# Splitting the index work of a gated depool and FFN kernel into two groups of four batches, and moving three small steps between engines

**Profile.** The page is one execution under the profiler, slowest core; times in us unless marked ns, Lnnn a source line. Parts: engine busy times, 40 slices in busy tenths (PEclk is TensorE's granted clock), DMA queues, the critical chain, the costliest instruction groups (busy, mean ns, idle before and its releaser), DMA issues.

```text
span 94.3 us, 1864 instructions
## 1 busy us (share of the span) xinstructions
PE 81.1 (86%) x598; PEld 71.8 (76%) x598; DVE 80.8 (86%) x170; ACT 53.8 (57%) x139; POOL 72.0 (76%) x69
## 2 busy tenths in 40 slices
PE   4971889973959999999997999899889999899950
PEld 1441777753859799989986998799779999798840
DVE  1489897999989979997999799979997994999960
ACT  0796608677969773965666466746674435313300
POOL 6216563699899999999998989898989975864500
PEclk9999958999999999999999999999999999999998
DMA  1999999999980085049020203020203022021153
GB/s 24 379 368 364 403 402 413 398 413 402 407 327 14 3 335 221 7 83 361 2 111 3 111 0 118 0 111 0 111 7 111 3 111 111 0 111 75 57 203 127
DMA packets 6827, 16.05 MB, mean 170 GB/s; under 512 B 896, under 2 KB 1408, under 8 KB 6816
## 3 DMA queue, kind: packets, MB, share of 16 engines
q1 hardware_dynamic: 6384, 15.44, 43.4%
q10 hardware_dynamic: 432, 0.47, 1.7%
HBM read 11.71 MB, written 4.19 MB: 169 GB/s over the span
## 4 chain that ended last, share of the span: by engine, by line
PE 47%; DVE 36%; issue 9%; POOL 2%; ACT 1%; DVEq 1%
PE a_ps L738 14%; PE b_ps L789 9%; DVE x_sb L430 8%; DVE u_sb L464 7%; PE dp_ps L798 5%; PE g_ps L776 5%; PE t_ps L764 4%; DVE bn L408 4%; DVE x1t_lo L434 3%; DVE pick L472 3%; PE b_ps L728 3%; DVE out_sb L454 3%; PE plug_ps L806 2%; PE plug_ps L807 2%; DVE hot_lo L504 2%
## 5 line engine op out<-in xcount | busy, mean ns | idle before, releaser
L673 POOL TENSOR_TENSOR xt_lo<-in_sb,xt_hi 128x512 fp32r<-128x512 f32 x16 | 21.5, 1346 | 7.4 <-ACT xt_hi L302 7.4
L668 POOL TENSOR_TENSOR out_sb<-x_sb,second_sb 128x512 f32<-128x512 f32 x16 | 21.4, 1336 | 3.0 <-DVE x_sb L430 3.0
L327 ACT CAST x1t_hi<-t_ps 128x512 fp32r<-128x512 f32 x16 | 9.4, 587 | 19.2 <-PE t_ps L764 19.2
L678 POOL TENSOR_TENSOR t_sb<-t_sb,in_sb 128x512 f32<-128x512 f32 x15 | 19.7, 1313 | 0.0
L738 PE MATMUL a_ps<-w_hi,xt_hi 128*128 128x256 f32 x60 | 18.9, 315 | 0.0
L789 PE MATMUL b_ps<-w_hi,x1t_hi 128*128 128x256 f32 x62 | 17.6, 284 | 0.0
L789 PE MATMUL b_ps<-w_lo,x1t_hi 128*128 128x256 f32 x62 | 17.5, 282 | 0.0
L789 PE MATMUL b_ps<-w_hi,x1t_lo 128*128 128x256 f32 x62 | 17.5, 282 | 0.0
L738 PE MATMUL a_ps<-w_lo,xt_hi 128*128 128x256 f32 x60 | 16.9, 281 | 0.0
L738 PE MATMUL a_ps<-w_hi,xt_lo 128*128 128x256 f32 x60 | 16.8, 281 | 0.0
L430 DVE TENSOR_TENSOR x_sb<-g_ps,t_sb 128x512 f32<-128x512 f32 x16 | 11.0, 685 | 5.4 <-PE g_ps L776 5.4
(11 more groups left out here) (117 smaller groups left out, 175.2 us busy)
## 6 DMA issues: line engine op xcount, KB each, us to landing
in_sb<-in_x SPq DMA_DIRECT2D x16, 512.0 KB, 8.6
out_x<-out_sb SPq DMA_DIRECT2D x15, 256.0 KB, 2.0
ctx_sb<-in_ctx SPq DMA_DIRECT2D x8, 256.0 KB, 6.2
second_sb<-in_second SPq DMA_DIRECT2D x1, 384.0 KB, 6.5
first_sb<-in_first ACTq DMA_DIRECT2D x1, 258.0 KB, 2.9
gb_sb<-in_gain_bias SPq DMA_DIRECT2D x1, 256.0 KB, 5.2
out_x<-out_sb SPq DMA_DIRECT2D x2, 128.0 KB, 2.1
con<-in_consts ACTq DMA_DIRECT2D x1, 131.0 KB, 4.3
```

Of the source, the lines that this page charges most:

```text
L327: A.copy(x1t_hi[:, i % 2], t2_ps[:]).then_inc(s["hi2"], 1)
L668: G.tensor_tensor(out_sb[:, i], x1_sb[:, i % 3], b2_b.unsqueeze(1).to_broadcast([P, 2, D]), ALU.add).then_inc(s["x1b_done"], 1)
L673: G.tensor_tensor(xt_lo[:, i % XR], xt_sb[:, i], xt_hi[:, i % XR].bitcast(F32), ALU.subtract).then_inc(s["xt_lo_done"], 1)
L678: G.tensor_tensor(t_sb[:, i % TR], t_sb[:, i % TR], x_sb[:, i], ALU.add).then_inc(s["tx_done"], 1)
```

**Timings so far.**

| what | value |
|---|---|
| median of 3 runs | 96.73 us (96.29 to 98.09) |
| the profiled execution's own time | 96.15 us |
| its span | 94.3 us |
| PE busy | 81.1 us (86%) |
| DVE busy | 80.8 us (86%) |
| POOL busy | 72.0 us (76%) |
| ACT busy | 53.8 us (57%) |
| chain that ended last | PE 47%, DVE 36%, "issue" 9%, POOL 2% |

**Task.**

```python
h = rmsnorm(layernorm(x), g_res) @ W_in + b_in
h_patch = rmsnorm(ctx, g_init)[..., :256]                     # 1024 patches per batch
bidx = cumsum(patch_lens, axis=1) - 1
boundary_mask = zeros((bsz, 512)).at[arange(bsz)[:, None], bidx].set(1)
depool = scan(s[t] = a * s[t-1] + c * h_patch[t])             # a, c constants
plug = clip(cumsum(boundary_mask, axis=1) - 1, 0, plen - 1)
x = x + tanh(g_xattn) * (depool[batch, plug] + h)
y = layernorm(x)
x = x + tanh(g_ffn) * (y @ W.T + b + (y @ V_r) @ C.T)
```

**Patch.**

- The index work is split by groups of four batches. Group 0 is made before the loop. The one-hot codes of group 1 are made by VectorE at the end of step i = 1, TensorE counts them in step 2 ahead of `attend(4)`, and VectorE makes the boundaries, running sums and expanded rows at the end of step 2. The total and the flag follow in steps 4 to 6. The counts move to free columns of the bank `dp_ps`.
- `scale_ctx` leaves VectorE: GpSimd multiplies ctx by the gain (`gain_ctx`), ScalarE scales the product.
- The low patch rows leave GpSimd: VectorE subtracts from PSUM (`dp_low`), and ScalarE's second copy `dp_f` goes away.
- The gate is put into the decay constants by GpSimd instead of into gain and bias by ScalarE. The first residual, its transposes and its split stand earlier in the order, GpSimd starts the first low part only after the codes of group 0, and the order of the start of ScalarE and TensorE changes.

```diff
-            def dp_parts(b):
+            def scale_ctx(b):
+                if b == 0:
+                    wait(act, "ctx_r", 1)
+                else:
+                    wait(act, "s1_done", ready1(b))
+                wait(act, "cg_done", b + 1)
+                wait(act, "dp_mm", b)
+                A.activation(u_sb[:], cg_sb[:, b % 2, :], ACT.Copy, scale=s1[:, b, TPB:TPB + 1]).then_inc(s["u_done"], 1)
+            def dp_high(b):
                 wait(act, "dp_mm", b + 1)
                 wait(act, "g_done", 2 * b - 2)
-                wait(act, "dpl_done", b)
                 A.copy(dp_hi[:, b % 2, :], dp_ps[:, 0:D]).then_inc(s["dph_done"], 1)
-                A.copy(dp_f[:], dp_ps[:, 0:D]).then_inc(s["dpf_done"], 1)
...
                 if i % 2 == 1 and b + 1 < B:
-                    dp_parts(b + 1)
+                    dp_high(b + 1)
...
                 if i + 2 < H:
                     scale(i + 2)
+                if i % 2 == 0 and b + 1 < B:
+                    scale_ctx(b + 1)
...
+            def dp_low(b):
+                wait(dve, "dph_done", b + 1)
+                V.tensor_tensor(dp_lo[:, b % 2, :], dp_ps[:, 0:D], dp_hi[:, b % 2, :].bitcast(F32), ALU.subtract
+                                ).then_inc(s["dpl_done"], 1)
...
+            def one_hots(n):
+                for hot, part, width in ((hot_hi, bhi, HI), (hot_lo, blo, LO)):
+                    last = V.tensor_tensor(
+                        hot[:, n],
+                        part[:].rearrange("p (c b) -> p c b", b=B)[:, :, 4 * n:4 * n + 4].unsqueeze(2).to_broadcast([P, PT, width, 4]),
+                        iota_hi[:, 0:width, :].unsqueeze(1).to_broadcast([P, PT, width, 4]), ALU.is_equal)
+                last.then_inc(s["hots"], 1)
+            def boundaries(n):
+                dve.wait_ge(s["counted"], n + 1)
+                V.scalar_tensor_tensor(out=bound[:, n], in0=count_ps, scalar=1.0, in1=block_mask, op0=ALU.min,
+                                       op1=ALU.mult).then_inc(s["bounds"], 1)
+                dve.wait_ge(s["bounds"], n + 1)
+                V.tensor_reduce(bound_own[:, n], bound[:, n].rearrange("p (b l) -> p l b", b=4), AX.X, ALU.max
+                                ).then_inc(s["own"], 1)
+                dve.wait_ge(s["own"], n + 1)
+                V.tensor_tensor_scan(inrow[:, n], reset_lo[:, 0:LO], bound_own[:, n], 0.0, ALU.mult, ALU.add
+                                     ).then_inc(s["inrow"], 1)
+                dve.wait_ge(s["inrow"], n + 1)
+                V.tensor_tensor(rows_below[:, n], less, inrow[:, n, LO - 1:LO].to_broadcast([P, HI]), ALU.mult)
+                V.tensor_tensor(
+                    own_rows[:, n], same.unsqueeze(1).unsqueeze(3).to_broadcast([P, TPB, HI, LO // TPB]),
+                    inrow[:, n].rearrange("p (a j) -> p j a", j=TPB).unsqueeze(2).to_broadcast([P, TPB, HI, LO // TPB]),
+                    ALU.mult).then_inc(s["expanded"], 1)
+            one_hots(0)
...
             V.reciprocal(s1[:, 0, TPB:TPB + 1], std1[:, 0, TPB:TPB + 1]).then_inc(s["ctx_r"], 1)
-            dve.wait_ge(s["gb_scaled"], 1)
-            scale_ctx(0)
+            dve.wait_ge(s["msk_in"], 16)
+            boundaries(0)
...
             sums1(0)
             make_pick(0)
+            dp_low(0)
             recip1_half(0)
...
+            residual(0)
             sums1(1)
-            residual(0)
+            sums2(0)
             recip1_half(1)
...
+            low2(0)
             sums1(2)
-            sums2(0)
             sums1(3)
+            recip2(0)
             dve.wait_ge(s["w2_mean"], 1)
             for k in range(KB):
                 last = V.tensor_tensor(w2_f[:, k, :], w2_g[:, k, :], mean2_ps, ALU.subtract)
             last.then_inc(s["w2_ready"], 1)
             recip1(1)
-            scale_ctx(1)
-            dve.wait_ge(s["totals"], 1)
-            V.tensor_scalar(beyond[:], total_ps, float(P), None, ALU.is_gt).then_inc(s["flag_in"], 1)
-            own_part(1).then_inc(s["expanded"], 1)
-            sums1(4)
             for i in range(1, H + 2):
                 b = i // 2
-                if i <= H:
+                if 1 < i <= H:
                     low2(i - 1)
+                if i == 1:
+                    sums1(4)
                 if i + 4 < H:
                     sums1(i + 4)
                 if i < H:
                     residual(i)
-                if i == 1:
-                    dve.wait_ge(s["flag_mm"], 1)
-                    V.tensor_copy(flag[:], flag_ps).then_inc(s["flag_set"], 1)
-                if i <= H:
+                if 1 < i <= H:
                     recip2(i - 1)
-                if i % 2 == 0 and b + 1 < B:
-                    scale_ctx(b + 1)
+                if i % 2 == 1 and b + 1 < B:
+                    dp_low(b + 1)
                 if i < H:
                     sums2(i)
...
+                if i == 1:
+                    one_hots(1)
+                if i == 2:
+                    boundaries(1)
+                if i == 4:
+                    dve.wait_ge(s["totals"], 1)
+                    V.tensor_scalar(beyond[:], total_ps, float(P), None, ALU.is_gt).then_inc(s["flag_in"], 1)
+                if i == 6:
+                    dve.wait_ge(s["flag_mm"], 1)
+                    V.tensor_copy(flag[:], flag_ps).then_inc(s["flag_set"], 1)
...
+            def gain_ctx(b):
+                pool.wait_ge(ctx_in[b], 16)
+                wait(pool, "u_done", b - 1)
+                G.tensor_tensor(cg_sb[:, b % 2, :], ctx_sb[:, b % 4, 0:D], ginit_b, ALU.mult).then_inc(s["cg_done"], 1)
...
+            pool.wait_ge(s["hots"], 1)
             low1(0)
+            pool.wait_ge(s["gb_in"], 16)
+            gain_ctx(0)
...
-                if i % 2 == 1 and b + 1 < B:
-                    dp_low(b + 1)
+                if i % 2 == 1 and b + 2 < B:
+                    gain_ctx(b + 2)
...
+            count(0)
+            keep_warm(2)
             pe.wait_ge(s["w1_hi_ready"], 1)
-            attend_first()
...
+            attend_first(True)
             pe.wait_ge(s["c_gated"], 1)
             for k in range(KB):
                 last = T.matmul(corr_ps[:, k, :], v_sb[:, k * P:(k + 1) * P], c_g[:], start=True, stop=True)
             last.then_inc(s["w2_corr"], 1)
-            attend(2)
+            gather(0)
+            attend(1)
...
-            T.matmul(flag_ps, beyond[:, 1:2], one[:], start=False, stop=True).then_inc(s["flag_mm"], 1)
-            pe.wait_ge(s["ident_made"], 2)
+            attend(2)
             for i in range(1, H + 2):
                 b = i // 2
                 if i == 2:
                     pe.wait_ge(s["w2_split"], 1)
-                    pe.wait_ge(s["flag_set"], 1)
-                if i <= H:
+                if 1 < i <= H:
                     transpose2(i - 1)
+                if i == 2:
+                    wait(pe, "dpl_done", 2)
+                    count(1)
+                if i == 3:
+                    wait(pe, "bounds", 2)
+                if i == 4:
+                    wait(pe, "dpl_done", 3)
+                    wait(pe, "inrow", 2)
+                    T.matmul(total_ps, batch_same, inrow[:, :, LO - 1], start=True, stop=True).then_inc(s["totals"], 1)
+                if i == 5:
+                    wait(pe, "flag_in", 1)
+                if i == 6:
+                    wait(pe, "dpl_done", 4)
+                    T.matmul(flag_ps, beyond[:, 0:1], one[:], start=True, stop=False)
+                    T.matmul(flag_ps, beyond[:, 1:2], one[:], start=False, stop=True).then_inc(s["flag_mm"], 1)
+                if i == 7:
+                    wait(pe, "flag_set", 1)
                 if i % 2 == 1 and b + 1 < B:
                     decay(b + 1)
```

More of the change, by code:

```diff
@@ L105, in build_gated_depool_ffn @@
         iota_hi = sb("iota_hi", [P, HI, 4], BF16)
-        hot_hi = sb("hot_hi", [P, 2 * PT, HI, 4], BF16)
-        hot_lo = sb("hot_lo", [P, 2 * PT, LO, 4], BF16)
+        hot_hi = sb("hot_hi", [P, 2, PT, HI, 4], BF16)
+        hot_lo = sb("hot_lo", [P, 2, PT, LO, 4], BF16)
         bound = sb("bound", [P, 2, 4 * LO], F16)
@@ L140, in build_gated_depool_ffn @@
         u_sb = sb("u_sb", [P, D])
-        dp_f = sb("dp_f", [P, D])
+        cg_sb = sb("cg_sb", [P, 2, D])
         dp_hi = sb("dp_hi", [P, 2, D], F32R)
@@ L173, in build_gated_depool_ffn @@
         ends_ps = g_ps[:].rearrange("p a b -> p (a b)")[:, 0:PT * B]
-        count_ps = t2_ps[:].rearrange("p a b -> p (a b)")[:, 0:2 * 4 * LO]
-        total_ps = t2_ps[:, 3, 0:2]
-        mean1_ps, corr_ps, mean2_ps, flag_ps = a_ps[1][:, 0, :], b_ps[0], b_ps[1][:, 0, :], b_ps[0][0:1, 0, 0:1]
+        count_ps, total_ps, flag_ps = dp_ps[:, D:D + 4 * LO], dp_ps[:, D + 128:D + 130], dp_ps[0:1, D + 160:D + 161]
+        mean1_ps, corr_ps, mean2_ps = a_ps[1][:, 0, :], b_ps[0], b_ps[1][:, 0, :]
         out_v = out.rearrange("b (p h j) d -> b p h (j d)", p=P, h=2)
@@ L182, in build_gated_depool_ffn @@
```

(110 more changed lines are left out.)

**Effect.** Slower: a run takes 10.9% more time than it did.

The changed kernel takes 107.54 us in the median of four runs (106.12 to 109.95), the kernel before 97.41 us in its four (96.29 to 99.71). The ratio is 1.109 with a 95% interval of 1.088 to 1.131: slower by 11%. The forecast was 98.6 us, with a range from 95.2 to 100.6.

The account below looks back on a forecast made before the run. VectorE and TensorE were taken to bound the loop together, VectorE alone the part before it. From 96.7 us, 2.6 came off in the loop, 3.0 (codes and counts) and 1.5 (bounds and rows) were added: 98.6 us, range 95.2 to 100.6.

Parts of the forecast that it names:

- What comes off ahead of the loop, and that it is lost again: Before the loop: first token work some 1.5 us earlier, mostly lost again before attend(3), which starts about when it did.
- TensorE stands still for the codes: Ahead of attend(4): TensorE waits for group 1's codes, 2 to 2.5 us on VectorE; with the counts 3.0 us added.
- The bounds and expanded rows, 1.5 us on the path: Step 2: group 1's bounds, sums and expanded rows add 3 us of VectorE, 1.5 us on the path, the rest in slack.
- What comes off in the loop: In the loop: scale_ctx, 1.15 us, gives way to dp_low, some 0.4; pairs of 9.53, 9.29, 9.28 take 8.49, saving 2.6 us.

**Why the prediction was wrong.**

The main cause of the 11% is the place of the second group's index work inside the loop: TensorE, which works in order, stands still for it, and its clock is low behind the stop. With the index work of all batches put back before the loop, and everything else of the change kept, the kernel took 100.0 us in place of 107.5, 3.8 above the kernel before of the same session in place of 10.1. With only the two code instructions of the second group made earlier on VectorE, and nothing taken out, it took 103.7 us.

The forecast was 96.7 - 2.6 + 3.0 + 1.5 = 98.6 us. The steps that failed are the price of the second group in the loop, 3.0 and 1.5 us, where the six steps that hold its work and its waits grew by 7.9; the start, which was put at nothing and grew by 3.5; and the clock, which no term held. Of the 11.4 us that the profiled span grew, 6.2 lie between the third and the fifth first-weight product, counted from 0 by half batch as in the code (14.88 us for 8.66), 1.7 in the next two pairs of steps, 3.5 ahead of the third product, and 1.1 behind VectorE's last instruction; 1.3 us came back later, and 0.3 was lost between the last of these products and VectorE's last instruction.

- **What comes off ahead of the loop, and that it is lost again: half right.** The prediction had the first token work 1.5 us earlier, most of it lost again, and the third first-weight product at its old time. That product started at 28.10 us and not at 24.64. The boundaries did start 1.7 us earlier (9.23 for 10.91). But VectorE did not alone set the pace there: the running sum of half the width took 1.22 us beside GpSimd, where the whole had taken 0.43, and the first decay began at 13.64 for 13.10. The first residual came early by 0.5 us (17.19 for 17.68) and not by 1.5. Then the second weights were ready late (VectorE waited 0.86 us for ScalarE's high part of the first transposed tile, whose low part stands ahead of them, and their subtraction started at 22.51 us and not at 20.75), and the ctx scaling on ScalarE ended at 25.7 us where VectorE's had ended at 22.7. Behind it the low clock took 1.1 us more. The prediction named the chain, but not its 3 us. This part was read from the traces; no run put back the old order of the start alone. In two other profiled executions with the same start the second decay began later still, by 1.9 and 2.6 us, at a lower clock before it. With the index work back before the loop, 3.8 us over the kernel before remained, and the third product started at 29.97 us: that remainder lies in the start, and which of its moves carries it stays open.
- **The clock: left out.** No term of the sum held it. TensorE worked 0.35 of the 3.7 us ahead of the second decay and 0.50 of the 3.5 ahead of the counts, and ran at 1.2 GHz behind both: the first-weight product of 12 matmuls took 1.97 and 2.32 us where it takes 1.42. With idle matmuls in both stops, and every wait kept, the stretch from the third to the fifth product took 13.11 us and not 14.88, and the kernel 104.4 us. So about 1.8 of the 6.2 us there is clock, and from the start of the second decay to that of the third product another 1.1 (1.26 us for 2.32). The Trainium skill, page "TensorE: Matmul & The Clock Gate", section "What's actually happening", says that the array has a cold clock of 1.2 GHz and a warm one of 2.4 and is set by how busy it has been; the trace agrees, with granted shares of full speed of 0.51 behind the first stop and 1.00 ahead of it.
- **TensorE stands still for the codes: right in kind, too small.** Forecast 3.0 us with the counts. TensorE stood 3.1 us and counted for 0.6, 3.7 together. The codes themselves took 2.0 us, as forecast (2 to 2.5); the wait holds what VectorE's step has ahead of them too, 1.7 us from the end of the residual at 31.27 to the first code at 32.96. The low clock comes on top. With the codes made before that residual, where VectorE stood idle for 5.1 us, the stretch fell from 14.88 to 9.91 us and the kernel to 103.7 (100.3 to 104.8). So of 6.2 us some 5, clock and all, hang on the place of two instructions.
- **The bounds and expanded rows, 1.5 us on the path: the wrong cost.** Forecast were 3 us of work, half of it on the path. It was about 1.6 us, from 41.44 to 43.0, with GpSimd idle for most of it. What cost was that TensorE waits for the first of them behind VectorE's whole step, 0.7 us; with them ahead of the step's residual the stretch from the third to the fifth product fell by 0.8.
- **The waits for the total and the flag: left out.** The prediction spoke of none. Each put the end of a VectorE step in front of the next decay; the two pairs of steps took 9.86 and 9.82 us. With these reads made ahead of the residual of the same step, on VectorE, they took 8.72 and 8.86.
- **What comes off in the loop: right in size per pair, half of it in vain.** Forecast were 2.6 us. The scaling of 1.15 us gave way to a subtraction of 0.40, and once the waits were over the pairs took 8.49 to 8.65 us, as forecast. But of the 2.6 us only 1.3 was seen (25.78 us for 27.09 in the last three pairs), mostly because the pair that had taken 9.53 now waited for the flag (9.82).

The rival that the ctx chain and the new start are the main cause falls as the main one: with the index work back before the loop and the ctx chain kept, 6.3 to 7.5 us came back. With only the ctx scaling and one root placed earlier on ScalarE the third product started 1.6 us earlier, which is within that spread, and the kernel took 107.3 us, as the low clock fell on the products behind it. A kernel with the codes, the reads and the ctx scaling all placed earlier, and idle matmuls in the first stop, was to reach 96 to 97.5 us and took 103.1 (100.7 to 103.4). So it is not shown that the split can be had for nothing.

**What to carry to other kernels.**

When work for a later stage is moved into a loop, look not for free time on the engine that does it but for the first instruction of the in-order engine that waits for it, and put the work into a hole that lies ahead of that wait. A read that only frees a shared bank for an engine on the critical path belongs at the start of the reader's step; at its end it ties the two engines together. And price a long stop of TensorE twice: the stop, and the slow matmuls behind it (here 3.7 us for the stop with the counts, and 1.8 for the clock).

**What the runs showed of the hardware.**

- **The clock's fall can move; a slightly shorter stop did not save it.** With the second decay started 0.55 us earlier it ran at the full clock (0.70 us for 1.22), but the two first-weight products behind it took 2.56 and 2.72 us, where in the changed kernel they took 1.97 and 2.32. With the stop ahead of the counts gone (the codes made earlier), the product behind it took 1.47.
- **The same program gets the low clock in some executions and not in others.** Three kernels with the same program up to the second decay had mean granted clocks of 1.00, 0.66 and 0.51 from 12 to 22 us, and the decay started at 25.78, 27.67 and 28.42 us. With the codes made before the residual, four runs took 100.30, 103.04, 104.37 and 104.79 us at mean granted clocks of 0.983, 0.966, 0.950 and 0.934. The kernel before lay within 2.2 us in the same session.
- **A small VectorE instruction can take as long as the GpSimd instruction beside it.** A scan of 16 columns and a product of 32 columns took 0.19 us each with GpSimd idle, and 1.17 and 1.19 us with GpSimd in tensor_tensor instructions of 1.29 and 1.26 us, whose ends they met. Before the loop of the changed kernel, beside GpSimd, the same two took 1.22 and 1.19 us. The Trainium skill, page "GPSIMD Engine Reference", section "8. Key points", says that GpSimd shares its SBUF interfaces with VectorE and contends with instructions that have two SBUF inputs; by that, the pair is what it describes, and the trace agrees.
- **1.1 us at the end is not put down to the change.** From VectorE's last instruction to the end of the span are 3.9 us in the changed kernel (101.8 to 105.7) and 2.8 before (91.5 to 94.3), and the last two stores took 3.0 us from issue to landing, for 2.1. The other six traces, with the same end, have 2.6 to 3.8 us there and 2.0 to 2.9 for the stores; with the codes, the reads and the ctx scaling all placed earlier it is again 2.9. Why the stores differ from one execution to the next is not known.
